# Three of eight z0 token groups scaled by ACT, POOL's layernorm chains in another order, shares added piece by piece

## The chip, the cores and the metric

The kernel runs on one core of a Trainium2 chip. The metric is the device time of one execution in microseconds (us). Engines: PE (TensorE, matmuls), DVE (VectorE), ACT (ScalarE), POOL (GpSimd), SP (SyncE, which issues the DMAs here). They run side by side and wait for one another by semaphores that the program sets by hand.

## The reference

The input is x of 4 x 128 channels x 128 x 128 positions, taken as 4 x 16384 tokens of 128 channels. First a metaformer block, with four matrices of 128 or 512 columns and layernorms over the channels:

```
xn = ln_c(x)                              # folded into ln0's scale
t  = ln0(xn)*g0 + b0                      # z0, t0
y1 = ln1(t)*g1 + b1                       # z1
t  = t + (sigmoid(y1)*y1) @ W_out.T       # att, t1
y2 = ln2(t)*g2 + b2                       # z2
w  = y2 @ W_whiten.T
r  = sigmoid(w @ W_recep.T)
t  = t + r * (square(relu(w @ W_key.T)) @ W_value.T)
x1 = x + 2 * t                            # both orientations of the image give the same
```

Then a mixture of 64 experts: `ln3(x1)` gives logits per token and expert, a softmax over the tokens, the 8 best tokens of each expert and batch; their layernormed rows, weighted and summed, go through the expert's two-layer network (512 wide, gelu), and the result, weighted again, is added to those 8 rows each of x1.

## The kernel before, in words

**Units.** The tokens are cut into 64 units of 1024 tokens (two batches with 512 each); a unit is a tile of 128 partitions x 8 groups x 128 channels. `run_steps` makes each engine walk the same steps, from step -4 to step 65; the middle is two hardware loops with four steps each turn. In step i an engine works on several units at once: d = i+4 (ln0: stats0, z0), a = i+3 (the multiply and add that make t0, then stats1, ln1 and half of z1), f = i+2 (rest of z1, y1, tanh, silu, att, t1, stats2, ln2), e = i+1 (z2, y2, first key chunk, residual), i (key, value, recep, rk), b = i-1 (x1, stats3, ln3, z3, its 32x32-block transpose and DMA), c = i-2 (gate logits, maximum, index, exp). Within a step the order of each engine's instructions is written out by hand, and an engine does nothing out of that order.

**POOL** in a step: the multiply and the add that make t0 (L369, L372), ln3 of b, ln1 of a, the residual add t1 + x of e (L383), ln0 of d, ln2 of f, and two small copies of the candidates of c (L396, L397). Each ln is `ln_on_pool` (L341): var (L344) and rstd by a power (L348) on 128x8 numbers; ln1 alone has neg_mean (L346) and shift (L351) as well, as its rows are scaled on ACT with scale and bias.

**DVE** in a step: z2 of e (`scale_rows`, L616), x1 of b (L641), stats3 (all stats are L609), y2_lo (L651), stats1 of a, z3 of b (L616), half of stats0 of d, silu of f (L625), the other half of stats0, the block transpose of z3 (L674), max (L678) and its negative, rk (L686), t1 of f (L693) and stats2, the index (L697), and the eight rows of z0 of d (L703). t1 is one buffer: DVE may write it for unit f only when POOL's residual add of the unit ahead, e, is done (`res_ready`). z0 is one buffer too.

**ACT** in a step: relu (L462) and square (L467) of the four hidden chunks, among them the second half of z1 (L471), y2_hi (L494), y1 (L503), tanh (L509), logits (L515); then the tanh of recep in two halves (L522), relu and square of the next unit's first chunk, exp (L531), the first half of the next z1 (L471).

**PE** in a step: key chunk 1, value 0, turn of rk, key 2, value 1, turn of z2 (waits for z2 and for x1, which frees the PSUM tile `misc`), key 3, half of value 2, turn of z1, value, gate (L943, waits for the block DMAs), value, recep, key 0 of the next unit, att (L962). The turns are transposes by matmul (L878), key and recep L888, value L903.

**SP** in a step: store of x1, load of x for unit i+5 (waits for the residual add, which frees the buffer), then 16 DMAs of 32 KB that move z3's blocks (L285).

**The head.** The weights are folded first (ACT L541 to L558, DVE's `split_weights` after step -4); ACT and PE enter their steps after it, POOL waits for the first two of the folded constants.

**The end.** After the experts, PE multiplies the expert outputs with the shares of the rows, 16 matmuls of 128x128 (L1054) in two halves into two PSUM tiles; DVE adds each half to the picked rows (L850), and POOL scatters the rows with 16 indirect DMAs (L450), of which each waits for the last of its half.

Of the kernel before, what the change touches and what calls it, by code (L numbers as in the profile page):

```python
# [50 lines left out]
LN_STEPS = {0: 2, 1: 4, 2: 2, 3: 2}  # L51

UNROLL = 4
Z1_FIRST = 4
AHEAD, BEHIND = 4, 2
# [5 lines left out]
def metaformer_kernel(nc, x, cst, wff, outs):  # L61
    ctx = ExitStack()
    with ctx:
# [51 lines left out]
        neg_mean = sb("neg_mean1", [P, GROUPS])  # L115
        shift1 = sb("shift1", [P, GROUPS])
# [39 lines left out]
        shift = sb("pool_shift", [P, 2])  # L156
# [21 lines left out]

        cst_loaded = sem("cst_loaded")
# [10 lines left out]
        t0_steps = sem("t0_steps")  # L190
# [23 lines left out]
        def at(u, d):  # L214
            return (u[0] + d, u[1])
# [138 lines left out]
        def _(pool):  # L354
            def ln(n, u):

                wait(pool, stats_ready[n], u)
                wait(pool, z_ready[n], at(u, -1))
                ln_on_pool(ln_steps[n], lambda k: wait(pool, ln_steps[n], u, LN_STEPS[n], k),
                           st[n][:, :, :], va[n][:, :], neg_mean[:, :] if n == 1 else None,  # L360
                           shift1[:, :] if n == 1 else None, rstd[n][:, :], n)

            def step(i):
                d, a, f, e, b, c = at(i, 4), at(i, 3), at(i, 2), at(i, 1), at(i, -1), at(i, -2)
                if real(a):

                    wait(pool, z_ready[0], a)
# [7 lines left out]
                if real(b):  # L375
                    ln(3, b)
                if real(a):
                    ln(1, a)
# [6 lines left out]
                if real(d):  # L385
                    ln(0, d)
# [28 lines left out]
            pool.wait_ge(fold_ready, 2)  # L415

# [22 lines left out]
            run_steps(pool, step, {UNITS: lambda: picked_ln(0)})  # L439
# [3 lines left out]
            for q in range(2):  # L443
                pool.wait_ge(final_ready, q + 1)
            for k in range(TOPK):
                for q in range(2):
                    if k:
# [9 lines left out]
        def _(act):  # L457
# [11 lines left out]
            def scale_z1(u, groups):  # L469
                for g in groups:  # L470
                    last = nc.scalar.activation(z1[:, g, :], t0[:, u[0] % 2, g, :], ACT.Identity,  # L471
                                                bias=shift1[:, g:g + 1], scale=rstd[1][:, g:g + 1])
# [3 lines left out]
            def step(i):  # L476
                a, f, e, c = at(i, 3), at(i, 2), at(i, 1), at(i, -2)
# [32 lines left out]
                if real(c):  # L510
# [5 lines left out]
                                         bias=col("gate_b")).then_inc(lg_ready, 1)  # L516
                if real(i):
# [79 lines left out]
        def _(dve):  # L597
# [5 lines left out]
            def stats(n, src, source_ready=None, halves=(0, 1)):  # L603
# [6 lines left out]
                if 1 in halves:  # L610
                    last.then_inc(stats_ready[n], 1)
# [15 lines left out]
            def step(i):  # L627
# [17 lines left out]
                if real(e):  # L645

                    wait(dve, recep_done, at(e, -2), 2)
                    for h in range(2):
# [3 lines left out]
                           ALU.subtract).then_inc(y2_lo_ready, 1)  # L652
                if real(a):
# [4 lines left out]
                if real(d):  # L658
                    wait_dma(dve, x_loaded[d[0] % 4], d, 4)
                    stats(0, xt[:, d[0] % 4, :, :], halves=(0,))  # L660
# [438 lines left out]
```

## Time and profile before

| | |
|---|---|
| median of 3 runs | 1480.57 us (1477.24 to 1480.9) |
| profiled execution, its own time | 1480.29 us |
| its span, first to last instruction | 1478.5 us |
| mean granted TensorE clock | 0.973 |
| busy | PE 1356.6 us (92%), DVE 1261.1 (85%), ACT 1144.8 (77%), POOL 1118.1 (76%) |
| DMAs, issue to landing | x load 3.4 us, z3's blocks 1.8 us, store 2.7 us |
| stretches | head to about 100 us, units in their steady beat from 120 to 1290, experts 1380 to 1446, shares and scatter to the end |

The profile is one execution. A group of rows in it shows a view of the trace: the timeline is in order of time, with start, length, engine and line, what is written from what, and in brackets the idle time of the engine ahead and what ended it. "x4" merges four alike. The chain of waits is followed back from the last instruction to what released it.

### The profile page before, as it was taken

The page shows a single profiled execution, that of the slowest core. Times are in us where ns is not written, and L with a number is a line of the kernel's source. Part 1 is how long each engine was busy: PE and PEld are TensorE (multiplying, and loading weights), DVE is VectorE, ACT ScalarE, POOL GpSimd, SP SyncE. Part 2 cuts the span into 40 slices and gives each one's busy share as a digit, 9 for nine tenths or more (in the row PEclk, how much of TensorE's full clock was granted, in tenths as well). Part 3 has the DMA queues.
Part 4 walks back from the last instruction along what each step waited for, and adds up shares of the span by engine and source line. Part 5 has one row for each costly group of instructions (what it writes and reads, how often), then busy time and mean ns, then how long its engine had stood idle before and what let it go on. Part 6 is the DMA issues. An engine that isn't in the chain of part 4 may idle for free.

```text
span 1478.5 us, 23780 instructions
## 1 busy us (share of the span) xinstructions
PE 1356.6 (92%) x6552; PEld 887.6 (60%) x6552; DVE 1261.1 (85%) x2674; ACT 1144.8 (77%) x1651; POOL 1118.1 (76%) x1012
## 2 busy tenths in 40 slices
PE   3799999999999999999999999999999999972692
PEld 2556666666666666666666666666666666641361
DVE  4799999999999999999999999999999999875551
ACT  3679888888988888898888889888888988851220
POOL 5788888888888888888888888888888888541104
PEclk9999999999999999999999999999999999995896
DMA  2152222222222222222222222222222222125770
GB/s 85 37 220 86 75 80 81 81 68 85 85 73 80 81 81 69 85 85 72 80 82 82 69 85 85 71 81 81 80 70 85 85 73 68 56 71 211 274 303 28
DMA packets 73404, 137.98 MB, mean 93 GB/s; under 512 B 19472, under 2 KB 52240, under 8 KB 69136
## 3 DMA queue, kind: packets, MB, share of 16 engines
q1 hardware_dynamic: 72336, 135.34, 27.5%
q0 software_dynamic: 1024, 2.10, 0.5%
q8 instruction: 21, 0.34, 0.1%
q14 instruction: 23, 0.19, 0.0%
HBM read 69.21 MB, written 34.60 MB: 70 GB/s over the span
## 4 chain that ended last, share of the span: by engine, by line
PE 80%; DVE 11%; issue 2%; POOL 2%; ACT 2%; DMA 2%; SPq 1%; DVEq 0%; POOLq 0%; ACTq 0%
PE kv L903 25%; PE key L888 20%; PE misc L878 12%; PE misc L962 8%; PE misc L888 6%; PE misc L943 5%; DVE work L616 2%; DVE work L703 2%; DVE stats L609 2%; DVE t_tok L693 2%; SPq L285 1%; PE key L1026 1%; PE kv L1002 1%; PE misc L1026 1%; DVE unit_index L697 1%
## 5 line engine op out<-in xcount | busy, mean ns | idle before, releaser
L903 PE MATMUL kv<-hidden,constants 128*128 128x512 f32 x1024 | 498.0, 599 | 2.1 <-ACT hidden L467 2.1
L348 POOL TENSOR_TENSOR rstd<-var,minus_half 128x8 f32<-128x8 f32 x256 | 422.2, 1649 | 15.0
L462 ACT ACTIVATE hidden<-key,bias_key_recep 128x1024 f32<-128x1024 f32 x256 | 282.7, 1104 | 67.2 <-PE key L888 65.3
L903 PEld LDWEIGHTS kv<-hidden,constants 128*128 128x128 f32 x1024 | 180.4, 189 | 166.2 <-issue 113.6
L467 ACT ACTIVATE hidden<-hidden 128x1024 f32<-128x1024 f32 x256 | 271.2, 1059 | 8.1
L369 POOL TENSOR_TENSOR work<-work,g_b_twice 128x1024 f32<-128x1024 f32 x64 | 202.0, 3157 | 33.1 <-DVE work L703 33.0
L609 DVE BATCH_NORM_STATS2 stats<-t_tok 128x6 f32<-128x256 f32 x512 | 182.1, 417 | 45.8 <-POOL t_tok L372 45.8
L888 PE MATMUL key<-y_chan_hi,w_key_recep_hi 128*128 128x512 f32 x512 | 218.6, 427 | 0.0
L471 ACT ACTIVATE z_tok<-t_tok,shift,rstd 128x128 f32<-128x128 f32 x512 | 208.9, 479 | 10.5 <-POOL shift L351 10.5
L888 PE MATMUL key<-y_chan_lo,w_key_recep_hi 128*128 128x512 f32 x512 | 201.4, 393 | 0.0
L888 PE MATMUL key<-y_chan_hi,w_key_recep_lo 128*128 128x512 f32 x512 | 200.4, 391 | 0.0
L609 DVE BATCH_NORM_STATS2 stats<-x_tok 128x6 f32<-128x256 f32 x512 | 189.5, 422 | 2.0 <-DMA x_tok<-x_dram 2.0
L344 POOL TENSOR_TENSOR var<-stats,eps_of_sums 128x8 f32<-128x8 f32 x256 | 54.1, 211 | 172.2 <-DVE stats L609 168.1
L878 PEld LDWEIGHTS misc<-ident,work 128*128 128x128 f32 x1024 | 114.4, 141 | 109.4 <-DVE work L616 53.3
L878 PE MATMUL misc<-ident,work 128*128 128x128 f32 x1024 | 142.4, 279 | 18.0 <-DVE work L616 6.8
L372 POOL TENSOR_TENSOR t_tok<-work,g_b_twice 128x1024 f32<-128x1024 f32 x64 | 154.9, 2420 | 5.0
L383 POOL TENSOR_TENSOR residual_tok<-t_tok,x_tok 128x1024 f32<-128x1024 f32 x64 | 153.6, 2400 | 0.0
L703 DVE TENSOR_SCALAR work<-x_tok,stats,rstd 128x128 f32<-128x128 f32 x512 | 137.0, 341 | 6.9 <-POOL rstd L348 6.9
L522 ACT ACTIVATE work<-misc,bias_key_recep 128x512 f32<-128x512 f32 x128 | 87.5, 689 | 66.4 <-PE misc L888 66.0
L962 PEld LDWEIGHTS misc<-constants,work 128*128 128x128 f32 x1024 | 127.1, 196 | 12.7 <-DVE work L625 7.9
L962 PE MATMUL misc<-constants,work 128*128 128x128 f32 x1024 | 128.3, 280 | 6.4 <-DVE work L625 6.4
L888 PEld LDWEIGHTS key<-y_chan_lo,w_key_recep_hi 128*128 128x128 f32 x512 | 96.4, 188 | 22.0
(162 smaller groups left out, 2117.6 us busy)
## 6 DMA issues: line engine op xcount, KB each, us to landing
x_tok<-x_dram SPq DMA_DIRECT2D x64, 512.0 KB, 3.4
out_dram<-x_tok SPq DMA_DIRECT2D x64, 512.0 KB, 2.7
work<-z_blocks SPq DMA_DIRECT2D x1024, 32.0 KB, 1.8
expert_weights<-wff_dram SPq DMA_DIRECT2D x16, 1024.0 KB, 9.3
work<-wff_dram SPq DMA_DIRECT2D x8, 1024.0 KB, 12.9
hidden<-wff_dram SPq DMA_DIRECT2D x4, 1024.0 KB, 8.2
x_tok<-wff_dram SPq DMA_DIRECT2D x4, 1024.0 KB, 11.3
constants<-cst_dram SPq DMA_DIRECT2D x1, 1026.5 KB, 5.7
```

What stands on the lines that cost most here:

```text
L348: tt(out=rs, in0=var, in1=g_half[:, :], op=ALU.pow).then_inc(s, 1)
L369: nc.gpsimd.tensor_tensor(out=z0, in0=z0, in1=gb0[:, 0:1, :].to_broadcast([P, GROUPS, P]), op=ALU.mult).then_inc(t0_steps, 1)
L372: nc.gpsimd.tensor_tensor(out=t0[:, a[0] % 2, :, :], in0=z0, in1=gb0[:, 1:2, :].to_broadcast([P, GROUPS, P]), op=ALU.add).then_inc(t0_step ...
L462: nc.scalar.activation(hid[:, ch, :], kps[ch % 2][:, :], ACT.Relu, bias=bias_kr[:, ch:ch + 1]).then_inc(relu_done, 1)
L467: nc.scalar.activation(hid[:, ch, :], hid[:, ch, :], ACT.Square).then_inc(sq_done, 1)
L471: last = nc.scalar.activation(z1[:, g, :], t0[:, u[0] % 2, g, :], ACT.Identity, bias=shift1[:, g:g + 1], scale=rstd[1][:, g:g + 1])
L609: last = nc.vector.bn_stats(st[n][:, g:g + 2, :].rearrange("p a s -> p (a s)"), pair(src, g))
L703: last = ts(z0[:, g, :], xt[:, d[0] % 4, g, :], st[0][:, g, 1:2], rstd[0][:, g:g + 1], ALU.subtract, ALU.mult)
L878: last = turn(ms[:, g * P:(g + 1) * P], src(g), ident[:, :])
L888: last = mm(dst[:, h * HALF:(h + 1) * HALF], wt[:, w:w + P], y[:, i[0] % 2, h * HALF:(h + 1) * HALF], start=(n == 0), stop=(n == 2))
L903: last = mm(kv[:, h * HALF:(h + 1) * HALF], col("w_value")[:, ch * P:(ch + 1) * P], hid[:, ch, h * HALF:(h + 1) * HALF], start=(ch == 0), ...
L962: last = mm(ms[:, g * P:(g + 1) * P], sl[:, g * P:(g + 1) * P], col("w_out"), start=True, stop=True)
```

## The change

- z0: DVE scales groups 0 to 4 (`Z0_DVE = 5`), ACT groups 5 to 7 with scale and bias, after the logits in its step. ln0 on POOL has therefore four instructions, with neg_mean and shift; the multiply on POOL waits for both parts.
- POOL's order in a step is ln3, ln0, ln1, residual, ln2.
- DVE's stats0 stands whole, ahead of stats1, with one wait more.
- In the head, POOL waits for the constants after step -4, and `split_weights` is after step -3.
- At the end the shares are multiplied, added and scattered one by one, in the scatter's order, over eight PSUM banks.

```diff
-LN_STEPS = {0: 2, 1: 4, 2: 2, 3: 2}
+LN_STEPS = {0: 4, 1: 4, 2: 2, 3: 2}
+Z0_DVE = 5
...
+        def added(q, k):
+
+            bank = (2 * k + q) % 8
+            t = (kps[0], kps[1], kv, ms)[bank // 2]
+            at = bank % 2 * HALF + (2 * k + q) // 8 * P
+            return t[:, at:at + P]
...
                 wait(pool, z_ready[n], at(u, -1))
+                if n == 0:
+                    wait(pool, z0_rest, at(u, -1))
                 ln_on_pool(ln_steps[n], lambda k: wait(pool, ln_steps[n], u, LN_STEPS[n], k),
-                           st[n][:, :, :], va[n][:, :], neg_mean[:, :] if n == 1 else None,
-                           shift1[:, :] if n == 1 else None, rstd[n][:, :], n)
+                           st[n][:, :, :], va[n][:, :], neg_mean[n][:, :] if n < 2 else None,
+                           shift[n][:, :] if n < 2 else None, rstd[n][:, :], n)
...
                 if real(a):
 
+                    wait(pool, z0_rest, a)
                     wait(pool, z_ready[0], a)
...
                 if real(b):
                     ln(3, b)
+                if real(d):
+                    ln(0, d)
                 if real(a):
                     ln(1, a)
...
-                if real(d):
-                    ln(0, d)
                 if real(f):
                     ln(2, f)
...
-            pool.wait_ge(fold_ready, 2)
-
...
-            run_steps(pool, step, {UNITS: lambda: picked_ln(0)})
+            run_steps(pool, step, {-AHEAD: lambda: pool.wait_ge(fold_ready, 2), UNITS: lambda: picked_ln(0)})
...
-            for q in range(2):
-                pool.wait_ge(final_ready, q + 1)
             for k in range(TOPK):
                 for q in range(2):
+                    pool.wait_ge(final_ready, 2 * k + q + 1)
                     if k:
...
                     nc.scalar.activation(lg[:, :], ms[:, 0:HALF], ACT.Identity,
                                          bias=col("gate_b")).then_inc(lg_ready, 1)
+                if real(d):
+                    wait(act, ln_steps[0], d, LN_STEPS[0])
+                    wait(act, t0_steps, a, 2)
+                    for g in range(Z0_DVE, GROUPS):
+                        last = nc.scalar.activation(z0[:, g, :], xt[:, d[0] % 4, g, :], ACT.Identity,
+                                                    bias=shift[0][:, g:g + 1], scale=rstd[0][:, g:g + 1])
+                    last.then_inc(z0_rest, 1)
                 if real(i):
...
+                if real(d):
+                    wait(dve, z_ready[0], at(d, -1))
+                    wait_dma(dve, x_loaded[d[0] % 4], d, 4)
+                    stats(0, xt[:, d[0] % 4, :, :])
                 if real(a):
                     wait(dve, t0_steps, a, 2)
                     stats(1, t0[:, a[0] % 2, :, :])
                 if real(b):
                     scale_rows(3, z3, x1[:, b[0] % 2, :, :], b)
-                if real(d):
-                    wait_dma(dve, x_loaded[d[0] % 4], d, 4)
-                    stats(0, xt[:, d[0] % 4, :, :], halves=(0,))
                 if real(f) and real(e):
                     silu(f)
...
-                if real(d):
-                    stats(0, xt[:, d[0] % 4, :, :], halves=(1,))
...
-                    for g in range(GROUPS):
+                    for g in range(Z0_DVE):
                         last = ts(z0[:, g, :], xt[:, d[0] % 4, g, :], st[0][:, g, 1:2],
                                   rstd[0][:, g:g + 1], ALU.subtract, ALU.mult)
                     last.then_inc(z_ready[0], 1)
...
-            run_steps(dve, step, {-AHEAD: split_weights, UNITS - 3: lambda: find(0), UNITS - 2: lambda: locate(0),
+            run_steps(dve, step, {1 - AHEAD: split_weights, UNITS - 3: lambda: find(0), UNITS - 2: lambda: locate(0),
...
-            for q in range(2):
-                dve.wait_ge(added_done, q + 1)
-                tt(final[:, q * TOPK:(q + 1) * TOPK, :].rearrange("p k c -> p (k c)"),
-                   picked[:, q * TOPK:(q + 1) * TOPK, :].rearrange("p k c -> p (k c)"), kps[q][:, :],
-                   ALU.add).then_inc(final_ready, 1)
+            for k in range(TOPK):
+                for q in range(2):
+                    dve.wait_ge(added_done, 2 * k + q + 1)
+                    tt(final[:, q * TOPK + k, :], picked[:, q * TOPK + k, :], added(q, k), ALU.add).then_inc(final_ready, 1)
...
-            for q in range(2):
-                for k in range(TOPK):
-                    last = mm(kps[q][:, k * P:(k + 1) * P], share[:, q, k * P:(k + 1) * P], ffn_o[:, q, :],
-                              start=True, stop=True)
-                last.then_inc(added_done, 1)
+            for k in range(TOPK):
+                for q in range(2):
+                    if 2 * k + q >= 8:
+                        pe.wait_ge(final_ready, 2 * k + q - 7)
+                    mm(added(q, k), share[:, q, k * P:(k + 1) * P], ffn_o[:, q, :],
+                       start=True, stop=True).then_inc(added_done, 1)
```

## Rows read from the trace of the kernel before

**Rows 1.** Chain of waits, 614 to 626 us: start, length, what
```profile
615.22 0.87 PE misc L878 x8
...
619.20 0.11 issue
619.31 1.16 PE misc L878 x8
...
625.34 1.04 PE misc L943 x3
```

**Rows 2.** Timeline of POOL, one unit: start, length, instruction, idle before it
```profile
597.70 3.22 POOL L369 TENSOR_TENSOR work<-work,g_b_twice 128x1024 f32<-128x1024 f32 x1 [0.55 <-DVE work L703]
...
603.61 1.65 POOL L348 TENSOR_TENSOR rstd<-var,minus_half 128x8 f32<-128x8 f32 x1
...
605.39 1.19 POOL L346 TENSOR_TENSOR neg_mean<-zeros,stats 128x8 f32<-128x8 f32 x1
...
608.41 2.40 POOL L383 TENSOR_TENSOR residual_tok<-t_tok,x_tok 128x1024 f32<-128x1024 f32 x1
...
611.05 1.65 POOL L348 TENSOR_TENSOR rstd<-var,minus_half 128x8 f32<-128x8 f32 x1
614.79 0.20 POOL L344 TENSOR_TENSOR var<-stats,eps_of_sums 128x8 f32<-128x8 f32 x1 [2.09 <-DVE stats L609]
615.07 1.71 POOL L348 TENSOR_TENSOR rstd<-var,minus_half 128x8 f32<-128x8 f32 x1
...
617.59 3.22 POOL L369 TENSOR_TENSOR work<-work,g_b_twice 128x1024 f32<-128x1024 f32 x1 [0.55 <-DVE work L703]
```

**Rows 3.** Timeline of DVE, the same unit
```profile
601.32 1.29 DVE L651 TENSOR_TENSOR y_chan_lo<-misc,y_chan_hi 128x512 fp32r<-128x512 f32 x2
603.41 1.43 DVE L609 BATCH_NORM_STATS2 stats<-t_tok 128x6 f32<-128x256 f32 x4 [0.81 <-POOL t_tok L372]
605.29 1.23 DVE L616 TENSOR_TENSOR work<-x_tok,rstd 128x1024 f32<-128x1024 f32 x1 [0.45 <-POOL rstd L348]
...
607.11 1.21 DVE L625 SCALAR_TENSOR_TENSOR work<-work 128x1024 f32<-128x1024 f32 x1
...
612.09 1.28 DVE L693 TENSOR_TENSOR t_tok<-t_tok,misc 128x512 f32<-128x512 f32 x2
...
615.30 2.14 DVE L703 TENSOR_SCALAR work<-x_tok,stats,rstd 128x128 f32<-128x128 f32 x8
617.36 1.21 DVE L616 TENSOR_TENSOR work<-t_tok,rstd 128x1024 f32<-128x1024 f32 x1
```

**Rows 4.** Timeline of ACT, the same unit
```profile
608.31 1.38 ACT L522 ACTIVATE work<-misc,bias_key_recep 128x512 f32<-128x512 f32 x2 [1.06 <-PE misc L888]
...
613.19 1.63 ACT L471 ACTIVATE z_tok<-t_tok,shift,rstd 128x128 f32<-128x128 f32 x4
```

**Rows 5.** Timeline of POOL and ACT in the head
```profile
11.67 2.34 POOL L369 TENSOR_TENSOR work<-work,g_b_twice 128x1024 f32<-128x1024 f32 x1 [2.26 <-DVE work L703]
...
17.10 0.23 ACT L558 ACTIVATE w_gate_centred<-kv 128x64 f32<-128x64 f32 x1
...
19.64 0.20 POOL L346 TENSOR_TENSOR neg_mean<-zeros,stats 128x8 f32<-128x8 f32 x1
```

**Rows 6.** Timeline of SP's DMA queue, the same unit as rows 2
```profile
611.39 10.03 SPq L285 DMA_DIRECT2D work<-z_blocks  x16
```

**Rows 7.** Timeline of the end, PE, DVE and POOL
```profile
1446.37 5.46 PE L1054 MATMUL key<-expert_out,residual_tok 128*128 128x128 f32 x32 [0.52 <-DVE expert_out L847]
1450.06 1.22 DVE L850 TENSOR_TENSOR residual_tok<-x_tok,key 128x1024 f32<-128x1024 f32 x1 [3.74 <-PE key L1054]
1451.87 1.22 DVE L850 TENSOR_TENSOR residual_tok<-x_tok,key 128x1024 f32<-128x1024 f32 x1 [0.59 <-PE key L1054]
1453.94 1.04 POOL L450 DMA_INDIRECT out_dram<-residual_tok,rows  x1 [78.20 <-DVE residual_tok L850]
1455.29 0.98 POOL L450 DMA_INDIRECT out_dram<-residual_tok,rows  x1 [0.30 <-issue]
```

More of the change, by code:

```diff
@@ L114, in metaformer_kernel @@
         va = [sb(f"var{n}", [P, GROUPS]) for n in range(4)]
-        neg_mean = sb("neg_mean1", [P, GROUPS])
-        shift1 = sb("shift1", [P, GROUPS])
+        neg_mean = [sb(f"neg_mean{n}", [P, GROUPS]) for n in range(2)]
+        shift = [sb(f"shift{n}", [P, GROUPS]) for n in range(2)]
         rstd = [sb(f"rstd{n}", [P, GROUPS]) for n in range(4)]
@@ L155, in metaformer_kernel @@
         shift_junk = sb("pool_shift_junk", [P, 2, TOPK])
-        shift = sb("pool_shift", [P, 2])
+        pool_shift = sb("pool_shift", [P, 2])
         pooled = sb("pooled", [P, 2, 2, P])
@@ L189, in metaformer_kernel @@
         z_ready = [sem(f"z_ready{n}") for n in range(4)]
-        t0_steps = sem("t0_steps")
+        z0_rest, t0_steps = sem("z0_rest"), sem("t0_steps")
         z1_turned, y1_ready, tanh_ready, silu_ready = sem("z1_turned"), sem("y1_ready"), sem("tanh_ready"), sem("silu_ready")
@@ L471, in scale_z1 @@
                     last = nc.scalar.activation(z1[:, g, :], t0[:, u[0] % 2, g, :], ACT.Identity,
-                                                bias=shift1[:, g:g + 1], scale=rstd[1][:, g:g + 1])
+                                                bias=shift[1][:, g:g + 1], scale=rstd[1][:, g:g + 1])
                 if g == GROUPS - 1:
@@ L476, in step @@
             def step(i):
-                a, f, e, c = at(i, 3), at(i, 2), at(i, 1), at(i, -2)
+                d, a, f, e, c = at(i, 4), at(i, 3), at(i, 2), at(i, 1), at(i, -2)
                 if real(i):
@@ L609, in stats @@
                         last = nc.vector.bn_stats(st[n][:, g:g + 2, :].rearrange("p a s -> p (a s)"), pair(src, g))
-                if 1 in halves:
-                    last.then_inc(stats_ready[n], 1)
+                last.then_inc(stats_ready[n], 1)
             def scale_rows(n, dst, src, u):
@@ L779, in pool_picked @@
                 then(stt(out=shift_junk[:, q, :], in0=weight[:, q, :], scalar=-1.0, in1=g_st[q][:, :, 1],
-                         op0=ALU.mult, op1=ALU.mult, accum_out=shift[:, q:q + 1]))
+                         op0=ALU.mult, op1=ALU.mult, accum_out=pool_shift[:, q:q + 1]))
                 for k in range(TOPK):
@@ L784, in pool_picked @@
                     if k == 0:
-                        last = ts(dst, row, wk, shift[:, q:q + 1], ALU.mult, ALU.add)
+                        last = ts(dst, row, wk, pool_shift[:, q:q + 1], ALU.mult, ALU.add)
                     elif k == 1:
```

## Prediction, written before the changed kernel ran

> **What bounds the kernel now.** The page's busy shares (in the table of the profile before) come first: PE 92%, DVE 85%, ACT 77%, POOL 76%. A share of 92% over the span, tail included, says that the middle is PE's. The chain of waits in the middle confirms it [rows 1]: nothing but PE pieces and a short gap or two a unit. One unit lasts from POOL's multiply to its next, 617.59 - 597.70 = 19.89 us [rows 2]. In it PE waits 0.11 us ahead of the turn of z2, and that turn takes 1.16 us where the same eight matmuls on rk take 0.87 [rows 1]; with these 0.40 us gone a unit would be 19.49. That is all that any relief of the other engines can give: 0.40 us a unit.
>
> Then the timelines of POOL, DVE and ACT over one unit [rows 2 to 4], read for who waits. PE's turn is late because DVE runs eight z0 rows (2.14 us) right ahead of the scaling of z2 at 617.36, though rstd2 was there at 615.07 + 1.71 = 616.78: DVE is 0.58 late. POOL stands idle twice: 2.09 ahead of ln2's var (for DVE's stats) and 0.55 ahead of the multiply (for z0) [rows 2]. ACT waits 1.06 ahead of the gate's tanh [rows 4].
>
> Two facts of POOL decide this case. First, its short instructions get longer beside a DVE instruction with two SBUF inputs: neg_mean takes 1.19 us at 605.39, when DVE's scaling of z3 (1.23) began at 605.29 [rows 2, 3], and 0.20 where DVE is quiet [rows 5]. The multiply (3.22) began 0.23 after z2's scaling and ends 2.24 after it; alone it takes 2.34 [rows 2, 3, 5]. Second, DVE's t1 (612.09) may not overwrite t1 before POOL's residual add of the unit ahead has read it. That add ended at 610.81, so 1.28 us of slack [rows 2, 3].
>
> The Trainium skill (SBUF — State Buffer, "SBUF: two separate sides") calls this an exclusive lock: whoever starts first has the shared ports for the whole instruction, the other blocks. The rows above agree. By it POOL's length per unit is not fixed but hangs on who is first by a tenth of a microsecond; that gives the second rival below.
>
> **z0 on ACT.** DVE loses three of eight rows: 3/8 of 2.14 = 0.80 us. z0 ends 0.22 before rstd2 instead of 0.58 after, so z2 starts 0.03 after rstd2 (as z3 does: 603.61 + 1.65 = 605.26, start 605.29) [rows 2, 3]. ACT gains three rows of the 128x128 kind: four take 1.63 [rows 4], so 1.2. They stand ahead of the gate's tanh, which has 1.06 us of idle before it and more behind it, and the wait there is for ln0's shift. Queued behind it on ACT are that tanh (DVE's rk and PE's att wait for it), then relu 0, its square, exp, and half of z1. In the schedule below the wait ends about 1.3 us after the logits; ACT is then busy about 18.8 of a unit, so it costs little while a unit is over 19.5. I take nothing; if PE ran at 19.49 it would be a few tenths. POOL's multiply now also waits for ACT's rows; these are done some 12.4 after the rstd2 before, over 7 us ahead of it.
>
> The skill's ScalarE: Activation LUTs, "Rules for kernel authors", speaks against the move: multiply and add belong on VectorE. The row prices are 0.27 on DVE and 0.40 on ACT. By the rule alone a unit would lose 0.4 us of engine time; as ACT has idle time, I don't count it.
>
> **stats0 moved ahead of stats1.** Four instructions, about 1.4 us, of which 0.81 were DVE's idle wait for t0 [rows 3]. stats1 starts some 0.6 later relative to t0, z3 had 0.45 of idle in front of it. z2 being earlier, DVE's y2_lo, stats0, stats1 end at 7.79 us after rstd2 (0.03 to z2; 3.85 from there to y2_lo, which is 601.32 + 19.89 - 617.36; then 1.2 and twice 1.35, each a little under its row's length, as DVE's instructions overlap by 0.08), and rstd3 comes at 7.83 (below). Costs nothing, just. Silu and transpose come earlier; they are bound elsewhere.
>
> **POOL's two added instructions and the new order.** The chain of ln0 gets neg_mean and shift, 0.2 each in quiet. More weighty: it ran at 611.05 behind the residual add, in the time in which DVE does t1 and stats2 and POOL would be idle. It now stands ahead of the add. So POOL's whole round lies on one closed loop: rstd2, z2 and multiply, add, ln3, ln0, ln1, residual, t1, stats2, rstd2. Step by step [rows 2, 3]:
> - rstd2 to z2's start 0.03; from there to the multiply's end (617.59 + 3.22 - 617.36) 3.45
> - to rstd3 (600.92 to 605.26) 4.34, at 7.82 in sum
> - a chain of four instructions with one of them blocked by z3, as before: 605.26 to the residual's start 608.41, 3.15
> - the second such chain without a block: 3.15 - 0.99 = 2.16
> - residual 2.40, and 0.04 to t1
> - t1's start to rstd2 (612.09 to 616.78) 4.69
> Sum 20.26 us against 19.89: 0.37 longer. The wait that went (0.58 on DVE) was on PE's path for 0.40; what comes late next is the residual add, at 15.5 after rstd2 where t1 could go at some 13 to 14. PE will stand about 0.5 to 0.8 a unit at the turn of z2.
>
> The block in the third bullet is a race: z3 starts 0.03 after rstd3 if DVE is free (7.79 against 7.82), neg_mean 0.13 after it. So DVE wins by 0.1. Bounds of this term: 0.99 more (both chains blocked, 21.25) and 0.99 less (neither, 19.27; PE's 19.49 then rules). I take one block, the rows' own value.
>
> The units with an ln0 that follow the fill are steps 3 to 59, 57 units: 57 x 0.37 = +21 us.
>
> **SP's queue.** The x load waits for the residual add, and the 16 block copies stand behind it: they run 611.39 to 621.42 [rows 6]. The add ends 15.50 after rstd2, before it was 610.81 + 19.89 - 616.78 = 13.92, so they are 1.6 later, 1.2 against the next unit. The gate matmul begins at 625.34 [rows 1], 3.9 after the last issue, and a copy takes 1.8 to land (table). 0.9 remains: nothing. Should it fail, PE waits by what is missing, under a microsecond a unit. The x tile itself is wanted over 9 us later.
>
> **The head.** ACT enters its steps only when the weights are folded, at 17.10 + 0.23 = 17.33. The three z0 rows of unit 0 end at 18.6, and POOL multiplies at 18.7, not 11.67 [rows 5]: 7.0 later. The neg_mean of ln1, 19.64, comes at 25.8 (multiply and add 18.7 + 2.34 + 0.08 + 2.34 = 23.5, ln0 of unit 1 2.16, var 0.16): 6.1. POOL's ln0 without the wait for the fold, and split_weights one step later, hide in this. Some of it is given back where waits overlap, and units 0 to 2 add a few tenths. I take +6, bounds +2 to +8.
>
> **The end.** The shares are added in 16 pieces instead of two. Before: first matmul 1446.37, first add 1450.06, POOL's first scatter 1453.94 [rows 7]. Then: one matmul (1450.06 - 1446.37 over eight, 0.46), an add of about 0.3, and the 0.9 that POOL took after the second add's end (1451.87 + 1.22): 1448.0. So 5.9 earlier; the 16 scatters follow at 1.35 [rows 7], which is slower than the pieces come, so all of it reaches the end. -5.9; at least -4, at most -6.5.
>
> **Sum.** 6 + 21 - 5.9 = +21 us on the profiled execution's 1480.29 (span 1478.5), which is 0.3 under the median of 1480.57: about 1502.
>
> **Rivals.**
> 1. PE rules after all: neither chain blocked, as DVE's two long two-input instructions (z3, silu) both fall into POOL's 1.65 pow, beside which DVE's z0 rows run unhindered now (615.07 and 615.30). Then a unit is 19.49: 57 x -0.40 = -23, in all 1458. For it: ACT's added rows may shift z3 and silu. Against: silu follows z3 at once, 2.4 us of blocking in a stretch in which POOL issues four short ones.
> 2. The race turns: neg_mean is before z3, and then shift is blocked by silu (silu 1.21, from 9.3 to 10.5 after rstd2, shift due at 9.9: 0.65). 20.26 - 0.99 + 0.65 = 19.92, no change in the middle; 1480.3 + 2 + 0.1 = 1482. By the lock rule of the skill named above this needs z3 only 0.1 later. Against: in this state ACT is not later, and z3 falls back.
> 3. ACT becomes the bound or both chains are blocked: 20.6 to 21.3, 1520 and over.
>
> **Numbers.** Forecast (one block) 0.56, in 1494 to 1510; rival 2 0.18; rival 1 0.19; rival 3 0.07. A difference under 0.3% (4.4 us) is what a measurement can't tell from none. Faster 0.2 (rival 1), same 0.17 (rival 2), slower 0.63. The range 1465 to 1512 leaves out most of rivals 1 and 3, about 0.2.
>
> **What would show it.** Right: a unit of about 20.3; L348 to L383 without idle on POOL between t0 and the residual; DVE's t1 idle ahead of it, released by the residual L383; neg_mean of ln0 about 1.2, of ln1 0.2; the turn of z2 on PE waiting for DVE; ACT's z0 rows waiting for POOL's shift; the first scatter some 5.9 sooner after the share matmuls' start. Wrong: PE unbroken at 19.5 with t1 waiting for att; or neg_mean at 0.2 in both.

## The result and the profile after

| | before | after | forecast |
|---|---|---|---|
| median | 1479.21 us (4 runs, 1477.24 to 1480.9) | 1566.29 us (4 runs, 1565.54 to 1566.99) | 1502, range 1465 to 1512 |
| ratio after / before, 95% interval | | 1.0592 [1.058, 1.0605] | 1.015 (1502 / 1480.57) |
| profiled execution: time, span | 1480.29, 1478.5 | 1565.54, 1563.8 | |
| mean granted TensorE clock | 0.973 | 0.974 | |
| mean unit, from t0's add of unit 7 to that of unit 59 | 19.908 | 21.316 | 20.26 |

The changed kernel is 5.9% slower. The direction was forecast, the size was not: of a loss of 85 us in the span the forecast had 21, and the measured time lies outside its range.

The page of after, its first part (busy time, share of the span, instructions) and its fourth (the chain of waits, shares by engine):

```profile
PE 1367.5 (87%) x6552; PEld 880.6 (56%) x6552; DVE 1218.8 (78%) x2496; ACT 1206.7 (77%) x1843; POOL 1186.1 (76%) x1140
...
POOL 49%; issue 22%; DVE 14%; PE 10%; ACT 1%; SPq 1%; POOLq 1%; DMA 1%; DVEq 0%
```

No engine is busy for more than 87% of the span, and the chain that ends last now runs through POOL for half of it; in the middle of before it was PE, piece after piece [rows 1]. POOL at 76% busy sets the pace: a loop through two engines leaves each of them idle in turn. The same stretch of the chain in after (start, length, what):

```profile
573.67 3.36 POOL work L380
577.12 2.38 POOL t_tok L383
...
582.66 2.61 POOL rstd L356
...
587.71 2.39 POOL residual_tok L396
590.21 1.29 DVE t_tok L706 x2
```

The multiply, the add, an ln's power, the residual add, DVE's t1: this is the closed loop of the prediction, in its order. Now the timeline of POOL in after, the unit that answers to [rows 2] (columns as there):

```profile
571.80 1.65 POOL L356 TENSOR_TENSOR rstd<-var,minus_half 128x8 f32<-128x8 f32 x1
...
573.67 3.36 POOL L380 TENSOR_TENSOR work<-work,g_b_twice 128x1024 f32<-128x1024 f32 x1
577.12 2.38 POOL L383 TENSOR_TENSOR t_tok<-work,g_b_twice 128x1024 f32<-128x1024 f32 x1
...
579.74 1.65 POOL L356 TENSOR_TENSOR rstd<-var,minus_half 128x8 f32<-128x8 f32 x1
...
581.51 1.19 POOL L354 TENSOR_TENSOR neg_mean<-zeros,stats 128x8 f32<-128x8 f32 x1
582.66 2.61 POOL L356 TENSOR_TENSOR rstd<-var,minus_half 128x8 f32<-128x8 f32 x1
585.36 0.20 POOL L359 TENSOR_TENSOR shift<-neg_mean,rstd 128x8 f32<-128x8 f32 x1
...
585.84 1.64 POOL L356 TENSOR_TENSOR rstd<-var,minus_half 128x8 f32<-128x8 f32 x1
...
587.71 2.38 POOL L396 TENSOR_TENSOR residual_tok<-t_tok,x_tok 128x1024 f32<-128x1024 f32 x1
592.91 0.20 POOL L352 TENSOR_TENSOR var<-stats,eps_of_sums 128x8 f32<-128x8 f32 x1 [2.82 <-DVE stats L624]
593.19 1.65 POOL L356 TENSOR_TENSOR rstd<-var,minus_half 128x8 f32<-128x8 f32 x1
```

And DVE's, the same unit, which answers to [rows 3]:

```profile
581.43 1.21 DVE L630 TENSOR_TENSOR work<-x_tok,rstd 128x1024 f32<-128x1024 f32 x1
582.56 1.22 DVE L639 SCALAR_TENSOR_TENSOR work<-work 128x1024 f32<-128x1024 f32 x1
...
590.21 1.29 DVE L706 TENSOR_TENSOR t_tok<-t_tok,misc 128x512 f32<-128x512 f32 x2 [0.82 <-POOL residual_tok L396]
```

A round of POOL has four powers, one for each ln (the first one shown belongs to the round before). Three take 1.64 or 1.65 us and one takes 2.61: ln0's, at 582.66. It began 0.10 after silu (582.56) on DVE. Just ahead of it ln0's neg_mean took 1.19, having begun 0.08 after z3 (581.43). So one chain of four instructions on POOL is blocked twice, that is, held up by a DVE instruction with two SBUF inputs: first by z3, then by silu. I had priced one block. Laid against the terms of the prediction, from rstd2 (571.80 + 1.65 = 573.45) to rstd2 (593.19 + 1.65 = 594.84):

| part of the loop | forecast | this unit |
|---|---|---|
| rstd2 to the end of the multiply, 573.67 + 3.36 | 0.03 + 3.45 | 3.58 |
| to rstd3, 579.74 + 1.65 | 4.34 | 4.36 |
| the chains of ln0 and ln1, to 587.71 | 3.15 + 2.16 | 6.32 |
| residual to t1, to 590.21 | 2.44 | 2.50 |
| t1 to rstd2 | 4.69 | 4.63 |
| sum | 20.26 | 21.39 |

Four of the five parts are within 0.1. The third is 1.01 too long, which is the second block. A unit in which it does not come, POOL and below it DVE:

```profile
624.46 1.20 POOL L354 TENSOR_TENSOR neg_mean<-zeros,stats 128x8 f32<-128x8 f32 x1
625.62 1.63 POOL L356 TENSOR_TENSOR rstd<-var,minus_half 128x8 f32<-128x8 f32 x1
...
625.62 1.28 DVE L639 SCALAR_TENSOR_TENSOR work<-work 128x1024 f32<-128x1024 f32 x1
```

Here silu on DVE began at 625.62, in the same hundredth as the power, and the power took 1.63. Such units last 20.4. They are one in four in the first half of the run and none later. Over all, ln0's power is over 2.5 us in 49 of 64 units and 1.6 or 1.7 in 15, of which eight are the first eight units; ln0's neg_mean is 1.2 in 55.

The longest waits of after between 400 and 1000 us (engine, line, waited for, sum, times, longest):

```profile
POOL var L352 <- DVE stats L624: 82.5, 29, 2.9
DVE work L699 <- ACT work L537: 64.1, 28, 2.5
ACT work L529 <- POOL shift L359: 61.0, 28, 2.4
...
PE misc L974 <- ACT work L537: 30.4, 28, 1.3
```

Read from the bottom: PE's att waits for ACT's tanh, the tanh stands behind the three z0 rows, and these wait 2.2 a unit for POOL's shift of ln0. This is where PE stands still longest in after. It is not what sets the unit (the last row's wait and DVE's for rk end before t1 may go), but it shows how far the new rows on ACT have tied ACT, and through it PE, to POOL.

**Where the 85.3 us of span are.** The add of unit 7 starts 9.97 later (the head and the filling of the pipeline), units 7 to 59 add 52 x 1.408 = 73.2, units 59 to 63 add 6.0 and the stretch from the last add to the share matmuls takes 0.7 less. The end, from the first share matmul to the end of the span, is 1563.8 - 1534.88 = 28.92 against 1478.5 - 1446.37 = 32.13 [rows 7], so 3.2 less.

### The profile page after: what moved, and what is told of

Same layout as the page of the kernel before. It is cut to its first block, busy times and chain, and to the rows that moved or that the text cites. A ratio compares the mean times of both kernels' runs of the same rounds, so it can differ in the third digit from the quotient of the medians.

```text
span 1563.8 us, 24218 instructions
## 1 busy us (share of the span) xinstructions
PE 1367.5 (87%) x6552; PEld 880.6 (56%) x6552; DVE 1218.8 (78%) x2496; ACT 1206.7 (77%) x1843; POOL 1186.1 (76%) x1140
## 4 chain that ended last, share of the span: by engine, by line
POOL 49%; issue 22%; DVE 14%; PE 10%; ACT 1%; SPq 1%; POOLq 1%; DMA 1%; DVEq 0%
POOL rstd L356 18%; POOL work L380 12%; POOL residual_tok L396 9%; DVE stats L624 5%; DVE t_tok L706 5%; POOL t_tok L383 3%; POOL var L352 3%; PE kv L915 2%; DVE work L716 1%; PE key L900 1%; POOL shift L359 1%; POOL neg_mean L354 1%; SPq L293 1%; PE key L1038 1%; PE misc L1038 1%
## 5 line engine op out<-in xcount | busy, mean ns | idle before, releaser
L356 POOL TENSOR_TENSOR rstd<-var,minus_half 128x8 f32<-128x8 f32 x256 | 471.6, 1842 | 10.0
L380 POOL TENSOR_TENSOR work<-work,g_b_twice 128x1024 f32<-128x1024 f32 x64 | 196.6, 3073 | 10.8 <-ACT work L529 10.8
L529 ACT ACTIVATE work<-x_tok,shift,rstd 128x128 f32<-128x128 f32 x192 | 80.8, 484 | 135.5 <-POOL shift L359 135.3
L624 DVE BATCH_NORM_STATS2 stats<-x_tok 128x6 f32<-128x256 f32 x512 | 183.4, 421 | 2.1 <-DMA x_tok<-x_dram 2.1
L699 DVE SCALAR_TENSOR_TENSOR work<-work,kv 128x1024 f32<-128x1024 f32 x64 | 78.2, 1221 | 132.1 <-ACT work L537 131.9
L974 PEld LDWEIGHTS misc<-constants,work 128*128 128x128 f32 x1024 | 121.2, 194 | 90.1 <-issue 62.1
L706 DVE TENSOR_TENSOR t_tok<-t_tok,misc 128x512 f32<-128x512 f32 x128 | 82.5, 684 | 56.7 <-POOL residual_tok L396 55.4
```

The costliest lines, as they stand in the source:

```text
L356: tt(out=rs, in0=var, in1=g_half[:, :], op=ALU.pow).then_inc(s, 1)
L380: nc.gpsimd.tensor_tensor(out=z0, in0=z0, in1=gb0[:, 0:1, :].to_broadcast([P, GROUPS, P]), op=ALU.mult).then_inc(t0_steps, 1)
L624: last = nc.vector.bn_stats(st[n][:, g:g + 2, :].rearrange("p a s -> p (a s)"), pair(src, g))
L974: last = mm(ms[:, g * P:(g + 1) * P], sl[:, g * P:(g + 1) * P], col("w_out"), start=True, stop=True)
```

## The experiments

Each kernel was timed beside the kernel before on the same chip. "Unit" is the mean period of t0's add on POOL from unit 7 to 59, as above: 19.908 before, 21.316 after.

| run | made from | median us | ratio to before, 95% | unit |
|---|---|---|---|---|
| tail_only | before | 1476.99 | 0.9991 [0.9981, 1.0001] | 19.910 |
| order_only | before | 1515.82 | 1.0255 [1.0238, 1.0272] | 20.485 |
| z3_silu_apart | after | 1520.07 | 1.0285 [1.0268, 1.0303] | 20.472 |
| t1_twice | after | 1460.22 | 0.988 [0.9864, 0.9897] | 19.520 |
| t1_twice_before | before | 1476.05 | 0.9986 [0.9973, 0.9999] | 19.911 |
| order_t1_twice | order_only | 1466.48 | 0.9919 [0.9902, 0.9935] | 19.706 |
| split_old_order | after | 1935.35 | 1.3098 [1.3076, 1.312] | 27.303 |
| stats0_early | before | 1482.58 | 1.0028 [1.0013, 1.0042] | 19.914 |
| t1_twice_head_end | t1_twice | 1448.16 | 0.9801 [0.9784, 0.9817] | 19.526 |
| stats0_early_t1_twice_end | before | 1448.72 | 0.9803 [0.9778, 0.9829] | 19.508 |

### Is it the order on POOL, or the rows on ACT? (order_only)

```diff
 # before, POOL
                 if real(b):
                     ln(3, b)
+                if real(d):
+                    ln(0, d)
                 if real(a):
                     ln(1, a)
...
-                if real(d):
-                    ln(0, d)
 # and DVE's stats0 whole ahead of stats1, as in after; all of z0 stays on DVE
```

> The kernel before with POOL's new order (ln0 ahead of ln1 and the residual) and stats0 moved ahead of stats1; all eight z0 rows stay on DVE, ln0 keeps two instructions, the end is the old one. Theory (POOL's round plus t1 and stats2 is one closed loop): the unit is the 20.4 us that after has with one block, less 0.3 for the two instructions that are gone, plus 0.55 for z0 on DVE: about 20.7 (20.3 to 21.6 by how many blocks there are), 1525 us in all (1505 to 1580). DVE's t1 waits for POOL's residual add. Rival (ACT's three rows ahead of the gate's tanh, waiting for ln0's shift, make the loss): with no rows on ACT the unit is 19.9 and the time 1479.

Measured: 1515.82, unit 20.485. The rival that blamed the added rows on ACT and the two added instructions on POOL (no loss without them) falls. ln0 has no neg_mean here, yet its power is hit: 2.5 in 57 of 64 units, where z3 starts 0.2 ahead of it. POOL and DVE, one unit:

```profile
560.99 2.50 POOL L348 TENSOR_TENSOR rstd<-var,minus_half 128x8 f32<-128x8 f32 x1
...
560.77 1.23 DVE L616 TENSOR_TENSOR work<-x_tok,rstd 128x1024 f32<-128x1024 f32 x1
```

Of the waits between 400 and 1000 us:

```profile
DVE t_tok L692 <- POOL residual_tok L385: 50.6, 30, 1.7
```

DVE's t1 waits 1.7 us in every unit for the residual add. z2 is some 0.6 behind rstd2, as before. So the order by itself makes the loop, and one block by z3 in it, with z0's 0.58 still there, gives 20.5. With the split, ln0 has a neg_mean as well, and that adds the second block: z3 holds the neg_mean, and the power behind it meets silu.

### What the second block is worth (z3_silu_apart)

```diff
 # after, DVE: half of stats1 between z3 and silu
                 if real(a):
                     wait(dve, t0_steps, a, 2)
-                    stats(1, t0[:, a[0] % 2, :, :])
+                    stats(1, t0[:, a[0] % 2, :, :], halves=(0,))
                 if real(b):
                     scale_rows(3, z3, x1[:, b[0] % 2, :, :], b)
+                if real(a):
+                    stats(1, t0[:, a[0] % 2, :, :], halves=(1,))
```

> The changed kernel with half of stats1 moved between DVE's scaling of z3 and silu. Theory: the second block (silu starts just as ln0's pow reads, pow 2.6 instead of 1.6) goes; all units have one block and are 20.4 to 20.6 long instead of 21.2 to 21.5, about 1515 to 1525 us in all; ln0's pow takes 1.6 in nearly all units. Rival (ACT's rows rule): pow's length matters as well, since ACT waits for ln0's shift, and DVE's rk comes sooner by up to 1.0, so this run alone does not tell the two apart; if the block is not the cause of the 1.0, the time stays at 1566.

Measured: 1520.07, unit 20.472, 0.84 less than after. The power of ln0 is back at 1.6, and neg_mean still takes 1.2 in 56 units. POOL, one unit:

```profile
588.94 1.20 POOL L354 TENSOR_TENSOR neg_mean<-zeros,stats 128x8 f32<-128x8 f32 x1
590.10 1.63 POOL L356 TENSOR_TENSOR rstd<-var,minus_half 128x8 f32<-128x8 f32 x1
```

The work of every engine is as in after; only the two-input instructions of DVE stand apart. 46 us of the loss go with it. The shorter power also lets ACT's rows, and with them rk, come sooner, so the time alone does not say which of the two paths gave the gain. DVE's next t1 does:

```profile
594.57 1.22 DVE L702 SCALAR_TENSOR_TENSOR work<-work,kv 128x1024 f32<-128x1024 f32 x1 [0.78 <-ACT work L537]
...
596.68 0.69 DVE L709 TENSOR_TENSOR t_tok<-t_tok,misc 128x512 f32<-128x512 f32 x1 [0.89 <-POOL residual_tok L396]
```

rk is over at 595.79, and t1 still waits 0.89 for POOL's residual add, so it is POOL's path that the edit made shorter. With one block, as the prediction had it, the unit is 20.47, not 20.26: 0.2 of the loop were missing in the sum as well.

### Is the single t1 buffer what closes the loop? (t1_twice)

```diff
 # after
-        t1 = sb("t1_tok", [P, GROUPS, P])
+        t1 = sb("t1_tok", [P, 2, GROUPS, P])
...
-                    wait(dve, res_ready, at(f, -1))
+                    wait(dve, res_ready, at(f, -2))
 # and every use of t1 takes the half of its unit
```

> The changed kernel with two t1 buffers, so that t1 no longer waits for the residual add of the unit ahead. Theory: the loop is open; POOL fills the 2.8 us that it stands idle for t1 and stats2, its own work is 18.6 a unit with two blocks, so PE rules again at 19.5 to 20.0 a unit: 1465 to 1500 us in all, with the longer head still in it. Rival (ACT's rows rule): the gate's tanh still waits for ln0's shift, nothing changes, over 1540.

Measured: 1460.22, faster than before by 1.2%, unit 19.520. The wait of t1 is gone; POOL and DVE, one unit:

```profile
562.58 1.01 POOL L359 TENSOR_TENSOR shift<-neg_mean,rstd 128x8 f32<-128x8 f32 x1
...
565.74 2.38 POOL L396 TENSOR_TENSOR residual_tok<-t_tok,x_tok 128x1024 f32<-128x1024 f32 x1
```

```profile
566.14 1.22 DVE L699 SCALAR_TENSOR_TENSOR work<-work,kv 128x1024 f32<-128x1024 f32 x1 [0.70 <-ACT work L537]
567.28 1.29 DVE L706 TENSOR_TENSOR t_tok<-t_tok,misc 128x512 f32<-128x512 f32 x2
```

t1 starts at 567.28, inside the residual add of the unit ahead, which ends at 568.12. That could not be with one buffer. With the loop open the blocks move too: neg_mean is short in 127 of 128, and shift is hit by silu instead (1.0 to 1.3 in 55 units), but POOL has room for it. The unit is the 19.49 that the prediction worked out for PE alone, within 0.03.

### Would two buffers have helped before? (t1_twice_before)

The same edit on the kernel before.

> The kernel before with two t1 buffers and nothing else. Theory: before, the residual add ends 1.28 us ahead of t1, so its wait is not on the loop; PE waits at the turn of z2 for DVE's z0 rows as ever. Unit 19.9, time 1478, no change. Rival (the second buffer helps by itself, and the gain of the changed kernel with it has nothing to do with z0 on ACT): about 1460.

Measured: 1476.05, unit 19.911. No gain in the beat. The small gain in time comes from the filling: unit 7's add starts at 138.45 instead of 143.14. Before, the residual add ended 1.28 us ahead of t1, and the buffer bound nothing. It is the new order that spends this slack.

### The order with two buffers (order_t1_twice)

order_only with the edit of t1_twice: all of z0 on DVE, POOL in the new order.

> The kernel with the new order and stats0 alone (z0 all on DVE), plus two t1 buffers. Theory: the loop is open, so the 0.6 us a unit that the order costs go, but z2 still comes 0.55 late behind eight z0 rows: unit 19.8 to 19.9, about 1478. Rival (the order itself brings the 19.5, not the three rows on ACT): unit 19.5, about 1458.

Measured: 1466.48, unit 19.706. Here my expectation fell: I thought DVE's eight z0 rows would hold z2 up as in before, for 19.8 to 19.9. Three units of four last 19.5, so eight z0 rows on DVE do not keep the unit from PE's length. The fourth lasts 20.3 to 20.6. POOL and then DVE in one of them:

```profile
639.09 3.86 POOL L348 TENSOR_TENSOR rstd<-var,minus_half 128x8 f32<-128x8 f32 x1
```

```profile
639.12 1.21 DVE L616 TENSOR_TENSOR work<-x_tok,rstd 128x1024 f32<-128x1024 f32 x1
640.24 1.22 DVE L625 SCALAR_TENSOR_TENSOR work<-work 128x1024 f32<-128x1024 f32 x1
```

The power and z3 start together, and here it takes 3.86: it is held by z3 and by silu, 2.2 in one instruction. It happens 12 times in the run. The rows on ACT do count under this order: with them (t1_twice) the unit is 19.520, without them 19.706.

### The rows on ACT with POOL's old order (split_old_order)

```diff
 # after, POOL
-                if real(d):
-                    ln(0, d)
                 if real(a):
                     ln(1, a)
...
+                if real(d):
+                    ln(0, d)
                 if real(f):
                     ln(2, f)
```

> The changed kernel with ln0 back behind the residual add on POOL, all else as changed. Theory: ACT's three rows stand ahead of the gate's tanh and wait for ln0's shift, which now ends some 5 us later; tanh, att, t1, stats2, ln2, multiply, add, ln3, ln1, residual, ln0 make one loop of about 23 us: 1650 to 1700 us. So ACT's place for the rows forces ln0 ahead of the residual. Rival (POOL's order is the only cause of the loss): 19.5 to 19.9 a unit, about 1460 to 1480.

Measured: 1935.35, unit 27.303; the direction was right, the size far off. ACT's timeline shows why ln0 had to come early once ACT scales rows of z0:

```profile
718.69 1.26 ACT L529 ACTIVATE work<-x_tok,shift,rstd 128x128 f32<-128x128 f32 x3 [6.85 <-POOL shift L359]
719.86 1.24 ACT L537 ACTIVATE work<-misc,bias_key_recep 128x512 f32<-128x512 f32 x2
```

And PE's att behind that tanh, here and, last, in after:

```profile
720.67 3.75 PE L974 MATMUL misc<-constants,work 128*128 128x128 f32 x16 [5.75 <-ACT work L537]
...
587.65 2.02 PE L974 MATMUL misc<-constants,work 128*128 128x128 f32 x16 [1.19 <-ACT work L537]
```

ACT stands for 6.85 us with the tanh behind the rows, so rk, att, t1 and stats2 all follow POOL's ln0, which itself follows the residual add; POOL then stands idle for 8.00 ahead of ln2's var. The loop goes once more round POOL, ACT, PE and DVE. Part of the excess is the clock. Between 400 and 800 us the granted TensorE clock is 0.88 of full speed here and 1.00 in after, while PE is busy 317 of these 400 us instead of 377. Such a low stretch comes in every unit of the steady beat, and att runs in it. In the unit shown the granted clock from 718 to 724.5 us is 0.50 (the lower level, 1.2 GHz), from 724.5 on 1.00. Before att PE stood idle for 5.75 us. The same 16 matmuls take 3.75 us instead of 2.02, and they are on the chain of waits: 1.7 us a unit. That is less than half of what the unit lies above the 23 or so expected. The rest I did not separate.

### Which half of order_only costs? (stats0_early)

```diff
 # before, DVE; POOL's order is left as it was
                 if real(d):
+                    wait(dve, z_ready[0], at(d, -1))
                     wait_dma(dve, x_loaded[d[0] % 4], d, 4)
+                    stats(0, xt[:, d[0] % 4, :, :])
                 if real(a):
                     wait(dve, t0_steps, a, 2)
                     stats(1, t0[:, a[0] % 2, :, :])
```

> The kernel before with stats0 moved whole ahead of stats1 and nothing else: POOL's order is the old one, z0 all on DVE, one t1 buffer. Theory, formed on the run with the new order and two t1 buffers: stats0's old place, in two halves ahead of and behind silu, held up DVE's rk and with it t1 by about 0.6 us; with stats0 in DVE's idle time rk is done before att, t1 waits for att alone, and PE rules at 19.5 a unit. The old order keeps the residual add ahead of t1. So 57 times 0.4 less: 1455 to 1460. Rival (z0's eight rows ahead of z2 hold PE as before, and the 19.5 came from POOL's order): 19.9 a unit, 1478.

Measured: 1482.58, unit 19.914. My theory (19.5) fell. Moving stats0 alone frees nothing, because ln1 is now blocked twice; POOL:

```profile
610.10 1.22 POOL L344 TENSOR_TENSOR var<-stats,eps_of_sums 128x8 f32<-128x8 f32 x1
611.29 1.24 POOL L346 TENSOR_TENSOR neg_mean<-zeros,stats 128x8 f32<-128x8 f32 x1
...
614.36 2.37 POOL L383 TENSOR_TENSOR residual_tok<-t_tok,x_tok 128x1024 f32<-128x1024 f32 x1
```

The residual add ends at 616.73, and t1 starts at 616.85. The trace puts t1's wait down to PE's att, but the time fits the residual add (in after, too, t1 starts 0.12 behind its end). The last experiment, in which a second t1 buffer on top of this edit gives 19.5, bears that out. The time is even 0.3% longer than before's. In the profiled executions unit 7's add starts 4.6 later, at 147.78, so that part of the loss is in the fill.

### The end (tail_only)

```diff
 # before, with the shares multiplied, added and scattered one by one as in after; POOL:
             for k in range(TOPK):
                 for q in range(2):
+                    pool.wait_ge(final_ready, 2 * k + q + 1)
                     if k:
```

> The kernel before with the piecewise end alone (16 share matmuls, adds and scatters one by one). Theory: the end is independent of the units and gives what the trace of after shows from the first share matmul to the end of the span, 28.9 us against 32.1: 3.2 us less, 1476. First scatter some 6.5 sooner after the first share matmul, pairs of scatters 3.0 apart instead of 2.5. The prediction said 5.9 less, 1473. Rival: the piecewise waits eat all, 1479.

Measured: 1476.99, which can't be told from no change by the time (interval up to 1.0001). The trace tells more: from the first share matmul (1446.19) to the span's end (1475.7) it takes 29.5 instead of 32.13, 2.6 less. POOL's scatters:

```profile
1447.42 1.05 POOL L456 DMA_INDIRECT out_dram<-residual_tok,rows  x1 [71.91 <-DVE residual_tok L857]
...
1465.61 0.97 POOL L456 DMA_INDIRECT out_dram<-residual_tok,rows  x1 [0.30 <-issue]
1467.35 0.96 POOL L456 DMA_INDIRECT out_dram<-residual_tok,rows  x1 [0.77 <-DMA out_dram<-residual_tok,rows]
1468.62 0.97 POOL L456 DMA_INDIRECT out_dram<-residual_tok,rows  x1 [0.30 <-issue]
```

The first one is 1.23 after the first matmul instead of 7.57, so 6.3 sooner. But two scatters now take 3.0 where before they took 2.54, and this gives back more than half.

### Two versions faster than both kernels

t1_twice_head_end is t1_twice with unit 0's z0 all on DVE (so that POOL's first multiply does not wait for ACT's fold) and one wait of POOL for all shares after the first pair:

```diff
+                    if d == (0, None):
+                        for g in range(Z0_DVE, GROUPS):
+                            last = ts(z0[:, g, :], xt[:, 0, g, :], st[0][:, g, 1:2],
+                                      rstd[0][:, g:g + 1], ALU.subtract, ALU.mult)
+                        last.then_inc(z0_rest, 1)
...
-                if real(d):
+                if real(d) and d != (0, None):
                     wait(act, ln_steps[0], d, LN_STEPS[0])
...
-                    pool.wait_ge(final_ready, 2 * k + q + 1)
+                    if k == 0:
+                        pool.wait_ge(final_ready, q + 1)
+                    elif k == 1 and q == 0:
+                        pool.wait_ge(final_ready, 2 * TOPK)
```

> The changed kernel with two t1 buffers, and two mends: unit 0's z0 rows all on DVE, so POOL's first multiply does not wait for ACT behind the folding of the weights; and POOL waits for all the shares once ahead of the second round of scatters, not ahead of each scatter. Theory: of the 3.1 us by which the changed kernel with two t1 buffers is late in the seventh unit some 2 to 4 go; pairs of scatters are 2.5 apart again instead of 3.0, 3 us less. 1460 minus 4 to 7: about 1454. Rival (the head's lateness is POOL's own work in the fill, and the scatters' distance is the DMA's): 1460.

Measured: 1448.16. The first add starts at 12.59 instead of 21.30 and unit 7's 8.7 sooner, more than the 2 to 4 I expected, and the end from the first share matmul takes 26.4 instead of 28.9. POOL's scatters:

```profile
1437.70 0.96 POOL L461 DMA_INDIRECT out_dram<-residual_tok,rows  x1 [0.30 <-DMA out_dram<-residual_tok,rows]
1438.97 0.97 POOL L461 DMA_INDIRECT out_dram<-residual_tok,rows  x1 [0.30 <-DMA out_dram<-residual_tok,rows]
1440.24 0.97 POOL L461 DMA_INDIRECT out_dram<-residual_tok,rows  x1 [0.30 <-DMA out_dram<-residual_tok,rows]
```

From the third on they are 1.27 apart: the waits, not the DMAs, had made a pair last 3.0.

stats0_early_t1_twice_end asks whether the rows on ACT are needed at all. It is the kernel before with stats0 moved, two t1 buffers and this end; z0 stays on DVE and POOL keeps its old order.

> As stats0_early, with two t1 buffers and the piecewise end with one wait for all shares. Theory: against stats0_early the end gives 6 us, the second t1 buffer 3 to 5 in the fill: about 1447 to 1450, as fast as the changed kernel with two t1 buffers and both mends (1448), without any z0 row on ACT. Rival (the rows on ACT are needed for 19.5): 1465 and over.

Measured: 1448.72 (4 runs, 1447.07 to 1454.47), unit 19.508. The two are equal within their intervals, so with stats0 early, a second t1 buffer and this end, ACT's rows and the new order on POOL together add nothing. ln1's var is held for 2.24 here by z3 and silu, and nobody waits for it.

## Why the prediction was wrong in its size

**What bounds before.** Right. 0.40 a unit was all there was to win, and the three kernels with two t1 buffers and either stats0 early and z0 on DVE, or z0 split, come to 19.51 to 19.53 against the 19.49 worked out.

**z0 on ACT.** Right for DVE: z2 starts 0.03 or 0.10 after rstd2 (0.58 in before) and no longer waits for z0. The price on ACT was not nothing in after, as I had taken it: the rows wait 2.2 a unit for POOL's shift (I had 1.3), and the tanh, rk and att behind them are late. It did not reach the end only because the residual add was later still, which was luck. split_old_order shows what stood behind this term. I had PE stand still 0.5 to 0.8 a unit at the turn of z2; it stands at att, for that tanh, more than there. The block DMAs, for which I had 0.9 of room, are a small wait of after: between 400 and 1000 us PE waits for them 10 times, 8.3 us in all.

**The loop.** Right in its form. order_only and t1_twice show both halves: the order makes the loop, and the single t1 buffer closes it.

**The step that failed** is the third and fourth item of the sum, "a chain of four instructions with one of them blocked by z3" and "the second such chain without a block". There were two blocks in the first chain, not one in all: z3 held neg_mean for 0.99, and when it was done silu, next on DVE, held the power for 0.97. It is in 49 of 64 units. The row for silu stood in the prediction [rows 3], 2.4 us of blocking by two instructions in a row were named in rival 1, silu against ln0 in rival 2 and "both chains blocked" at 21.25 in the bounds, at a chance of 0.07. What was not done is to walk the timeline on: neg_mean is released when z3 ends, silu starts at that moment, and POOL's next instruction after neg_mean is due 1.2 later, which is the same moment. In before half of stats0 stands between z3 and silu, and the power behind neg_mean is 0.57 ahead of silu, at 607.11 [rows 3]:

```profile
606.54 1.63 POOL L348 TENSOR_TENSOR rstd<-var,minus_half 128x8 f32<-128x8 f32 x1
```

Moving stats0 ahead took away just that gap. z3_silu_apart puts a gap back and gets 46 us of the loss back. I had written of the moved stats0 "Costs nothing, just". Together with the neg_mean that the split gives ln0 it cost the second block; with the same move and no such neg_mean (order_only) one block is left.

The rest of the loop was 0.2 short: with one block it is 20.43 to 20.47. Of the 64 us missed (85.3 - 21), the second block is 52 x 0.84 = 44, these 0.2 are 52 x 0.2 = 10, units 0 to 6 are 4, units 59 to 63 another 4 and the end 2.7.

**Head.** POOL's first multiply begins at 18.81 (18.7 forecast), the first add 7.14 later than before. Unit 7's add is 9.97 later, where I took 6 and at most 8. The regular blocks of ln0 are not the reason, as the first comes with unit 8, behind that add. With two t1 buffers the same add is 6.9 sooner (146.25 instead of 153.11), so the single buffer is paid for in the fill as well; how the excess divides was not worked out.

**End.** -5.9 forecast, -3.2 measured. The first scatter came 6.46 sooner (1.11 after the matmul instead of 7.57), somewhat more than the 5.9 worked out, but the 1.35 a scatter that I took from the first gap of before [rows 7] did not hold: 3.0 a pair in after, 2.54 before.

**Rivals.** Rivals 1 and 2 did not come. Rival 3 (1520 and over, of which both chains blocked was one case) had the right side and got 0.07. A chain blocked twice has the same price as two chains blocked once, and that was in the bounds of the term, but the range stopped at 1512 instead of at the bound's 57 x 1.36 = 78 us.

The Trainium skill (SBUF — State Buffer, "SBUF: two separate sides") has whoever starts first hold the shared ports for the whole instruction. For neg_mean this is what the rows show, with z3 first by 0.08: 1.19 instead of 0.20. It also fits the power that silu leads by 0.10: 2.61 instead of 1.65. By the same rule silu, when the power leads, should wait for the power's whole 1.65. The rows differ: in before the power runs from 606.54 to 608.17, and silu from 607.11 for 1.21, its usual length. The measurement decides.

**Open.** Why neg_mean gets in between z3 and silu in after, while a power in order_t1_twice (3.86) and a var in the last kernel (2.24) were held by both. And what, beside the 1.7 us that the clock costs in att, makes the 27.3 of split_old_order so much longer than expected.

## What to carry to other kernels

When a closed loop through one engine's round decides, and its instructions can be held by another engine's, walk both timelines past the first hold: what is released starts beside the other engine's next instruction, so two such instructions in a row cost two holds, and an instruction that reads one SBUF tensor between them is worth its place. A reordering that spends the slack of a single buffer is paid every unit; look for the buffer first (one more t1 turned +5.9% into -1.2%), and test the plain fix without the clever one: 1448.16 us with z0 on ACT, 1448.72 without. A term near a race belongs in the range with its full bound.

## What the runs showed of the hardware that I had not expected

- POOL's 128x8 power takes 1.65 us alone, 2.5 to 2.6 when a DVE instruction with two SBUF inputs starts 0.1 to 0.2 ahead of it, 3.86 when it starts with one and a second follows at once, and 1.63 when silu starts in the same hundredth (625.62) or 0.57 behind it. In the 12 cases like the one of 3.86 the power is recorded 0.02 to 0.08 ahead of z3, and it is held all the same, so recorded starts do not tell who is first finer than some hundredths. A tenth of a microsecond decides about 1 us.
- A hold falls on whichever POOL instruction comes next. In after the multiply takes 3.36 at 573.67 behind two copies of 0.19, and 2.38 at 596.10, where the copy of the index ahead of it took 1.22.
- An indirect scatter of POOL comes every 1.27 us with one wait ahead of it; with a second wait on DVE's semaphore a pair lasts 3.0 instead of 2.54, although that semaphore had long been reached. Why a wait that is already met costs some 0.23 each is not known.
